# A four-layer graph network: destination counts from chunk ends, source counts moved into the first sweep

**Trace summary.** The page is one execution under the profiler, slowest core; times in us unless marked ns, Lnnn a source line. Parts: engine busy times, 40 slices in busy tenths (PEclk is TensorE's granted clock), DMA queues, the critical chain, the costliest instruction groups (busy, mean ns, idle before and its releaser), DMA issues. The chain is left out here.

```text
span 6390.8 us, 90868 instructions
## 1 busy us (share of the span) xinstructions
PE 3964.4 (62%) x20362; PEld 3198.7 (50%) x20362; DVE 3646.1 (57%) x10637; ACT 2759.1 (43%) x6616; POOL 4510.8 (71%) x4587
## 2 busy tenths in 40 slices
PE   5666666633666666668888888343444446666565
PEld 4555666532555555546655555333333346664443
DVE  6777777777878888756666666111101034445555
ACT  3788888822111111245555554111111158873333
POOL 2777777723777777757777776677777777777664
PEclk8787777866888888877788887555555579987777
DMA  4444444522655555542222224322222245552113
GB/s 123 123 130 130 132 132 128 127 35 57 197 135 136 135 137 138 141 74 69 71 71 71 71 71 57 96 77 77 76 76 76 73 120 166 167 162 64 51 50 40
DMA packets 479907, 649.20 MB, mean 102 GB/s; under 512 B 119419, under 2 KB 325898, under 8 KB 479382
## 3 DMA queue, kind: packets, MB, share of 16 engines
q0 software_dynamic: 155552, 345.75, 21.6%
q1 hardware_dynamic: 323831, 297.64, 17.0%
HBM read 495.50 MB, written 150.71 MB: 101 GB/s over the span
## 5 line engine op out<-in xcount | busy, mean ns | idle before, releaser
L677 POOL DMA_INDIRECT e_ring<-table,gather_i x880 | 932.2, 1059 | 286.4 <-issue 266.8
L677 POOL DMA_INDIRECT e_ring<-filter_rows,gather_i x880 | 886.3, 1007 | 305.0 <-issue 267.7
L1980 POOL DMA_INDIRECT rows_by_src<-rs_out,key x880 | 866.0, 984 | 320.6 <-issue 259.3
L677 POOL DMA_INDIRECT gl_ring_f<-table,gather_i x880 | 855.6, 972 | 333.4 <-issue 249.9
L677 POOL DMA_INDIRECT kv_ring<-keys_values,gather_i x880 | 875.9, 995 | 297.9 <-issue 238.0
L1950 PE MATMUL rs_ph<-nodes,rs_hot_t 128*128 x1760 | 449.2, 436 | 681.5 <-ACT rs_out L1967 657.5
L1950 PEld LDWEIGHTS rs_ph<-nodes,rs_hot_t 128*128 128x128 f32 x1760 | 387.1, 324 | 744.0 <-issue 744.0
L1911 DVE TENSOR_SCALAR rs_hot_t<-rs_rows,part 128x512 f32<-128x512 bf16 x220 | 113.0, 515 | 983.5 <-PE rs_ph L1950 967.5
L1364 PE MATMUL e_pa<-e_msg,e_hot 128*128 128x128 f32 x3520 | 573.0, 315 | 145.5 <-DVE e_msg L1557 141.1
L1364 PEld LDWEIGHTS e_pa<-e_msg,e_hot 128*128 128x128 f32 x3520 | 521.4, 227 | 174.7 <-DVE e_msg L1557 170.1
L2119 PE MATMUL gl_sum_f<-gl_ring_f,gl_hot_f 128*128 128x128 f32 x1760 | 297.9, 323 | 466.2 <-DVE arena L2166 274.1
(11 more groups left out here) (449 smaller groups left out, 9657.4 us busy)
## 6 DMA issues: line engine op xcount, KB each, us to landing
rows_by_src<-e_filler SPq DMA_DIRECT2D x256, 260.0 KB
arena<-rows_by_src SPq DMA_DIRECT2D x256, 260.0 KB
at_rows<-local_rows SPq DMA_DIRECT2D x220, 128.0 KB
e_rows<-local_rows SPq DMA_DIRECT2D x220, 128.0 KB
rs_rows<-local_rows SPq DMA_DIRECT2D x220, 128.0 KB
e_attr<-edge_attr SPq DMA_DIRECT2D x880, 25.0 KB
kv_ring<-keys_values,gather_i POOLq DMA_INDIRECT x880
e_ring<-table,gather_i POOLq DMA_INDIRECT x880
```

The lines of the kernel that those rows point to most:

```text
L677: pool.indirect_dma_start(ring[:, r, u, :], None, table, bass.IndirectOffsetOnAxis(index, 0)).then_inc(arrived[r], 16)
L1980: pool.indirect_dma_start(table, bass.IndirectOffsetOnAxis(place, 0), out[:, r, u, :], None, bounds_check=SLOTS_R - 1, oob_is_err=False).t ...
```

**Timings so far.**

| what | value |
|---|---|
| median of 3 runs | 6397.5 us (6388.44 to 6406.57) |
| profiled execution | 6392.59 us |
| its span | 6390.8 us, mean granted TensorE clock 0.756 |
| PE busy | 3964.4 us (62%) |
| DVE (VectorE) busy | 3646.1 us (57%) |
| ACT (ScalarE) busy | 2759.1 us (43%) |
| POOL (GpSimd) busy | 4510.8 us (71%) |
| counting passes, line 463 | 98, of 1069 to 1085 ns |

**Reference program.**

```python
edge_index = jnp.stack([src, dst])           # x: 6250 x 128
x = _layernorm(x + _L0_gnn_ref(x, edge_index, edge_weight, ...))          # attention over incoming edges, softmax per node
x = _layernorm(x + _L1_gnn_ref(x, edge_attr_32, ..., edge_index))         # MLP on (x[src], x[dst], attr), summed at dst
x = _layernorm(x + _L2_gnn_ref(x, edge_index, edge_weight, edge_attr_50, ...))  # filter times x[src], summed at dst
x = _layernorm(x + _L3_gnn_ref(x, src, dst, ...))   # means by dst and by src, then a gated cell
# in L0:  q, k, v, skip = x @ (Wq, Wk, Wv, Wskip) + biases;  out = (agg + skip) @ Wo + bo + x
# in L1:  h = relu(x[src] @ W1s + x[dst] @ W1d + attr @ W1e + b1)
# in L3:  a_in = mean of feat_in[src] at dst;  a_out = mean of feat_out[dst] at src
```

**Modification.** The 49 source passes run in the first sweep, on the same line as the destination passes did. The destination counts use that the edges are sorted: for each bucket bound, a chunk whose last number is below the bound lies whole below it ("full"), and at most one more chunk holds the bound ("open"). A product with `open` picks that one chunk for each bucket, and a VectorE pass of 416 columns for each half counts in it; one more product counts the full chunks. The numbers of the sources are loaded in the setup, and no longer behind the attention stage.

```diff
-        loads = [(c.dst_i, t["dst"].rearrange("(p n) -> p n", p=P))]
+        loads = [(c.src_i, t["src"].rearrange("(p n) -> p n", p=P)),
+                 (c.dst_i, t["dst"].rearrange("(p n) -> p n", p=P))]
...
             act.wait_ge(loaded, 16 * (len(loads) + 2))
+            act.activation(c.src_f, c.src_i, ACT.Copy).then_inc(copied, 1)
             act.activation(c.dst_f, c.dst_i, ACT.Copy).then_inc(copied, 1)
...
             s = small[0:NB, :]
-            dve.wait_ge(m, M["ends"])
-            done(dve.tensor_copy(s[:, 0:1], ps[0:NB, 0:1]), "ends")
+            done(dve.tensor_scalar(s[:, 7:8], c.part[0:NB, :], float(P), float(P), ALU.mult, ALU.add))
+            dve.wait_ge(m, M["chunks"])
+            for h in range(2):
+                done(dve.tensor_scalar(junk[0:NB, h, :], psw[0:NB, h, 0:CHUNK // 2], s[:, 7:8], 0.0, ALU.is_lt, ALU.add, accum_out=s[:, 5 + h:6 + h]))
+            done(dve.tensor_tensor(s[:, 0:1], s[:, 5:6], s[:, 6:7], ALU.add))
+            done(dve.tensor_tensor(s[:, 0:1], s[:, 0:1], ps[0:NB, 4:5], ALU.mult))
+            done(dve.scalar_tensor_tensor(out=s[:, 0:1], in0=ps[0:NB, 5:6], scalar=float(CHUNK), in1=s[:, 0:1],
+                                          op0=ALU.mult, op1=ALU.add), "ends")
...
-            mark(pe.matmul(ps[0:NB, 0:1], c.dst_counts[:, :], c.ones[:, 0:1], start=True, stop=True), "ends")
+            pe.matmul(ps[0:NB, 4:5], c.open[:, :], c.ones[:, 0:1], start=True, stop=True)
+            pe.matmul(ps[0:NB, 5:6], c.full[:, :], c.ones[:, 0:1], start=True, stop=True)
+            for h in range(2):
+                ins = pe.matmul(psw[0:NB, h, 0:CHUNK // 2], c.open[:, :], c.dst_f[:, h * CHUNK // 2:(h + 1) * CHUNK // 2], start=True, stop=True)
+            mark(ins, "chunks")
...
-def count_bucket(c, dve, key, counts, junk, counted, b):
-
-    if b >= NB:
-        return
-    at_least(dve, counted, b if counts is c.dst_counts or b < NT // 2 else b - NT // 2, None)
-    dve.tensor_scalar(junk, key, c.bounds[:, bass.ds(b, 1)], 0.0, ALU.is_lt, ALU.add, accum_out=counts[:, bass.ds(b, 1)]).then_inc(counted, 1)
+def count_sources(c, dve, junk, counted, k):
+
+    if k < NB:
+        at_least(dve, counted, k, None)
+        dve.tensor_scalar(junk, c.src_f, c.bounds[:, bass.ds(k, 1)], 0.0, ALU.is_lt, ALU.add, accum_out=c.src_counts[:, bass.ds(k, 1)]).then_inc(counted, 1)
+    if k == NB:
+        dve.tensor_scalar(c.full[:, :], c.bounds[:, :], c.dst_f[:, CHUNK - 1:CHUNK], None, ALU.is_gt).then_inc(counted, 1)
+        dve.tensor_scalar(c.open[:, :], c.bounds[:, :], c.dst_f[:, 0:1], None, ALU.is_gt).then_inc(counted, 1)
+        dve.wait_ge(counted, NB + 2)
+        dve.tensor_tensor(c.open[:, :], c.open[:, :], c.full[:, :], ALU.subtract).then_inc(counted, 1)
...
-              store=keep, beside=lambda dve, k: count_bucket(c, dve, c.dst_f, c.dst_counts, junk, counted, k))
+              store=keep, beside=lambda dve, k: count_sources(c, dve, junk, counted, k))
...
-        load_whole(nc, c, arena(c, B2_0, [NT, F]), c.skip, "skip", also=(src_i, c.src.rearrange("(p n) -> p n", p=P)))
+        load_whole(nc, c, arena(c, B2_0, [NT, F]), c.skip, "skip")
...
-            ("v", lambda e: e.tensor_copy(src_f, src_i)),
...
-              vector=lambda e, k, po: e.tensor_tensor(at_tile(y, k), po[:, 0:F], at_tile(c.x, k), ALU.add),
-              beside=lambda dve, k: count_bucket(c, dve, src_f, c.src_counts, arena(c, ACC0, [CHUNK]), src_counted, k // 2) if k % 2 == 0 else None)
+              vector=lambda e, k, po: e.tensor_tensor(at_tile(y, k), po[:, 0:F], at_tile(c.x, k), ALU.add))
...
-              beside=lambda dve, k: count_bucket(c, dve, c.src_f, c.src_counts, arena(c, ACC0, [CHUNK]), src_counted, NT // 2 + k // 2) if k % 2 == 0 else None,
```

More of the change, by code:

```diff
@@ L260, in stage_lists @@
         fields_i = arena(c, ACC0, [JC, P, 3], I32)
-        by_we = arena(c, ACC0 + 3 * JC * P, [PIECE, F])
+        by_we, junk = arena(c, ACC0 + 3 * JC * P, [PIECE, F]), arena(c, ACC0, [2, CHUNK // 2])
         rows_bf = arena(c, ACC0 + 4 * 1024, [JC, P], BF16)
@@ L274, in stage_lists @@
         M = {name: n + 1 for n, name in enumerate([
-            "ends", "starts", "row", "first", "cols", "order", "bucket", "turnedsrc", "turneddst", "turnedw"])}
+            "chunks", "starts", "row", "first", "cols", "order", "bucket", "turnedsrc", "turneddst", "turnedw"])}
         @block.vector
@@ L1714, in attention_layer @@
                       lambda e, k, po, ring: e.activation(at_tile(q_full, k, 0, F), po[:, 0:F], ACT.Copy, scale=1.0 / D ** 0.5)],
-              store=keep, beside=lambda dve, k: count_bucket(c, dve, c.dst_f, c.dst_counts, junk, counted, k))
+              store=keep, beside=lambda dve, k: count_sources(c, dve, junk, counted, k))
         stage_lists(nc, c, t, q_full)
         stage_attention(nc, c)
-        src_i, src_f = arena(c, QUERY0, [CHUNK], I32), arena(c, B1_0 + NT * F, [CHUNK])
-        load_whole(nc, c, arena(c, B2_0, [NT, F]), c.skip, "skip", also=(src_i, c.src.rearrange("(p n) -> p n", p=P)))
-        c.src_f = src_f
+        load_whole(nc, c, arena(c, B2_0, [NT, F]), c.skip, "skip")
         acc, heads, y = arena(c, ACC0, [NT, C_END]), arena(c, B1_0, [NT, F]), arena(c, B2_0, [NT, F])
@@ L1734, in attention_layer, with load_whole @@
             ("v", lambda e: e.tensor_tensor(heads, heads, y, ALU.add)),
-            ("v", lambda e: e.tensor_copy(src_f, src_i)),
         ])
-        src_counted = c.semaphore("src_counted")
         sweep(nc, c, "wo", [(lambda k: at_tile(heads, k), P)], [(None, bias(c, "L0_bo"), 0, F), (0, c.w["wo"][:, :], 0, F)],
-              vector=lambda e, k, po: e.tensor_tensor(at_tile(y, k), po[:, 0:F], at_tile(c.x, k), ALU.add),
-              beside=lambda dve, k: count_bucket(c, dve, src_f, c.src_counts, arena(c, ACC0, [CHUNK]), src_counted, k // 2) if k % 2 == 0 else None)
+              vector=lambda e, k, po: e.tensor_tensor(at_tile(y, k), po[:, 0:F], at_tile(c.x, k), ALU.add))
         norm_stage(nc, c, "norm0", y, heads, small, affine=(c.w["gamma"][:, :], c.w["beta"][:, :]), plus=arena(c, ACC0, [NT, F]))
-def load_whole(nc, c, to, table, name, also):
+def load_whole(nc, c, to, table, name):
     with ExitStack() as ctx:
@@ L1751, in _ @@
             sp.dma_start(to, table.rearrange("t p f -> p t f")).then_inc(loaded, 16)
-            sp.dma_start(*also).then_inc(loaded, 16)
-            sp.wait_ge(loaded, 32)
+            sp.wait_ge(loaded, 16)
 def stage_src_lists(nc, c, before, previous, w_both, b_both):
@@ L1829, in edge_mlp_layer @@
         c.by_dst = full
-        src_counted = c.semaphore("l1_src_counted")
         c.w["w1e_by_tile"] = ctx.enter_context(nc.sbuf_tensor("l1_w1e_by_tile", [P, U * F], F32))
@@ L2309, in gnn_kernel @@
         with ExitStack() as early:
-            c.dst_f = arena(c, B1_0 + 4096, [CHUNK])
+            c.src_f, c.dst_f = (arena(c, B1_0 + 4096 + n * CHUNK, [CHUNK]) for n in range(2))
             c.before, c.previous = sb(early, "before", [P, P]), sb(early, "previous", [P, P])
-            c.dst_counts = sb(early, "dst_counts", [P, NB])
-            c.dst_i = arena(c, ACC0 + 2048, [CHUNK], I32)
+            c.full, c.open = (sb(early, n, [P, NB]) for n in ("dst_full", "dst_open"))
+            c.src_i, c.dst_i = arena(c, ACC0 + 2048, [CHUNK], I32), arena(c, ACC0 + 2048 + CHUNK, [CHUNK], I32)
             attention_layer(nc, c, t, small)
```

**After the run.** Change in run time: -0.27%.

The changed kernel takes 6378.2 us, the median of 18 runs (6369.2 to 6396.31), against 6395.27 us before, also of 18. The ratio is 0.9973 with a 95% interval of 0.9966 to 0.998: 17 us faster, and between 13 and 22. The prediction was 6387 us, 10 us faster, in a range of 6371 to 6401.

What follows compares the result with a forecast made beforehand. It took VectorE to pace the two later sweeps and TensorE the first; 14.6 us removed less 5 us added, net 10 us of 6397, gave 6387 us, range 6371 to 6401.

Steps and rivals of the forecast that it cites:

- The passes do not come back in the first sweep: First sweep: 49 passes before and after, TensorE bounds it, busy 61.88 of 62.30 us against 53.28 us of VectorE.
- Output projection: Output-projection sweep: freed of 25 passes, it runs at TensorE's 0.44 us a tile; some 44 tiles times 0.26 us, 11 us.
- Layer 1: Layer-1 sweep: freed of 24 passes, 0.62 us a tile; some 44 times 0.08 us, 3.5 us, less stores: 3 us.
- The source load and copy: Copy behind the attention layer goes, 0.6 us saved; the load moves to the setup, with a second copy of 0.9 us.
- a wash: Load of the sources: it only moves from one exposed place to another, so no gain or loss.
- a second copy in the setup: Ahead of the first sweep, on ScalarE: one added copy costing 0.9 us.
- The list chain: Serial chain of the list stage: added tiny and wide products, two VectorE passes and tiny steps cost 3 to 5 us.
- The sum: Whole kernel: 14.6 us removed, 5 us added, net 10 us of 6397, 0.16%.

**Why the prediction was right about the mechanism and short on the size.**

**The main cause.** The kernel got faster because 49 counting passes of 1.07 us left two sweeps in which VectorE set the pace. With 49 passes of the same size put back there, and everything else left as changed, the kernel took 6408.93 us, against 6389.37 us for the changed kernel on the same chip: 19.6 us, the whole gain; 15.0 us of them are in those two sweeps. In the traces the output-projection sweep falls from 35.8 to 23.8 us (means of three), and VectorE, which waited for TensorE 3 times in 50 tiles, now waits 43 times.

**The passes do not come back in the first sweep: right.** The prediction said that TensorE bounds the first sweep and that passes beside it are free. In the old kernel with the new destination counts and no pass at all in that sweep, the stretch took 67.5 us; with 49 passes it takes 66.4 to 67.9 us in seven traces.

**Output projection, 11 us forecast: 12.0 measured** (means of three traces each, 35.8 and 23.8 us). TensorE's own 0.44 us a tile was read from the few tiles of the old trace in which VectorE did not hold it, and the new sweep keeps that pace from its fourth tile on in one trace and from its sixth and seventh in the two others.

**Layer 1, 3 us forecast: 2.3 measured** (44.8 to 42.6 us with the source lists behind). TensorE needs 0.62 us a tile of the 0.70 there were, 3.5 us for 44 tiles. The prediction let stores take 0.5 us of that, and they seem to take more: in the three traces of the new sweep ScalarE waits 3.4, 4.0 and 5.2 us for stores, and the stretch takes 41.5, 42.5 and 43.7 us in the same order. No run changed the stores alone.

**The source load and copy.** The copy behind the attention was forecast to save 0.6 us; the stretch of VectorE work that held it, ahead of the output projection, lost 0.45 us. Moving the load was called a wash, and a second copy in the setup was booked at 0.9 us. Load and second copy together gave 0.4 us back: 1.1 us less behind the attention, 0.7 us more in the setup. So this part was booked about 1.3 us too dear.

**The list chain, 3 to 5 us forecast: 4.8 measured**, the upper end. TensorE's granted clock is 0.50 there, 1.2 GHz, and the two wide products took 2.99 us, against 1.4 forecast at full clock and 2.8 at half. The sweep before it runs at a granted clock of 1.00, and then TensorE had no work for 3.25 us. This agrees with "TensorE: Matmul & The Clock Gate" of the Trainium skill (What's actually happening), which calls the throttled clock the default and says that activity releases it. "FP8 and Floating Point Precision" of the Trainium skill (TensorE Precision Notes) counts four passes for a true fp32 product; an estimate from that, 832 columns times 4 at 1.2 GHz, is 2.8 us, and the trace has 2.99.

**The sum: short by 7 us.** The terms were added up to a gain of 10 us, and the stages up to the layer-1 edge stage, without the attention, did gain 9.5 us (399.4 to 389.9 us, means of three traces a side). No term missed by more than 1.3 us, and the misses nearly cancel. But the measured times say 17 us, 13 to 22, and a second comparison gave the same ratio of 0.9973. The step that failed is the one that took the sum of the touched stages for the change of the whole: the prediction gave the stages without an edit no part in it. That the 17 us lie in the forecast range is owed to its lower end of 6371 us, 26 us below the 6397 that it started from, for which no term was given.

What the other 7 us are stays open. The stages without an edit, in which GpSimd gathers and scatters, average 5998 us in three traces with the old counting and 5997 us in three with the new, but two traces of one and the same kernel lie 15.4 us apart in them, so three a side cannot show 7 us. Two explanations were tried, and neither was borne out. One more entry of the unchanged kernel came out at a ratio of 1.0001 (0.9992 to 1.001), so its place in the comparison does not favour a kernel. The new places in memory on the old kernel gave 0.9998 (0.9989 to 1.0007), which speaks against them and just leaves room for 7 us; the changed kernel with its small arrays back in their old places gave 0.9978 (0.9969 to 0.9987), which holds both 10 and 17 us.

The unexplained part, the gain by the ratio less the gain of a kernel's own early stages, has one sign in every kernel with the new destination counts. It is 8 us in the changed one (17.3 less 9.5) and 5 us in the one with the small arrays in their old places (14.1 less 9.0). It is 5 us each in the changed kernel with 49 passes put back and in the old kernel with the new destination counts alone (both 6 us slower in the early stages and 1.3 us by the ratio). In the last three it lies within the interval of the measurement.

**What to carry to other kernels.**

Work that rides "beside" a pipelined sweep is free only as long as its engine keeps some idle time at the sweep's own pace: compare the busy time of the engine with the stretch, one sweep at a time, and the pace of the next-slowest engine where it is not held gives the gain. Here 49 such passes cost nothing beside TensorE at 1.2 us a tile (61.9 us for 50), and about 14 us beside TensorE at 0.44 and 0.62 us a tile. It can pay to buy such a free place with a serial chain, here 4.8 us, but look at the granted clock there: here the products behind 3.25 us without work ran at a granted clock of 0.50.

**What the runs showed that was not expected.**

- Executions of one kernel differ by more than this change's early stages bring: 6369.2 to 6396.31 us over 18 runs. The scatter goes with the gathers and scatters on GpSimd: in two traces of the kernel before, the mean of 880 gathers was 1059 and 1067 ns, and the two layers' edge stages together took 2440.2 and 2450.5 us. In the eight traces the two with the most time in these instructions (4430 and 4431 us) have the longest gather stages (6007 and 6006 us), and the three with the least (4410 to 4416 us) have the shortest (5991 to 5994 us). Why the instructions themselves vary is open.
- The profiled execution can be a kernel's slowest, as here: its span was 3.6 us longer than before, while the median was 17 us shorter. Only stage by stage did it show the gain.
